# Heads turned in 32x32 blocks on VectorE, and TensorE's attention program written out step by step

**Profiler page.** How to read it: one execution, slowest core, us unless ns; L and a number is a source line. 1 busy time by engine, 2 the same in 40 slices (tenths; PEclk the granted TensorE clock), 3 DMA queues, 4 the chain that set the end, 5 groups by cost and what they waited for, 6 DMA issues and landing times.

```text
span 828.5 us, 27918 instructions
## 1 busy us (share of the span) xinstructions
PE 764.4 (92%) x8512; PEld 551.3 (67%) x8512; DVE 570.9 (69%) x1830; ACT 436.0 (53%) x1032; POOL 488.4 (59%) x718
## 2 busy tenths in 40 slices
PE   4699999999999999999999999998249999999995
PEld 3466666666666666666666666665138888888874
DVE  4767787777877777777777777774657666666542
ACT  3266666666666666666666666655104333333331
POOL 4677677776777667777677776775342443333311
PEclk8799999999999999999999999999659999999999
DMA  5777667776677766787767877672351222222210
GB/s 172 192 188 201 178 169 194 196 202 180 168 194 197 199 192 182 208 206 216 201 185 207 211 211 202 171 189 64 152 188 46 87 79 79 77 77 86 86 33 8
DMA packets 101990, 129.90 MB, mean 157 GB/s; under 512 B 11725, under 2 KB 88551, under 8 KB 101416
## 3 DMA queue, kind: packets, MB, share of 16 engines
q1 hardware_dynamic: 96616, 115.96, 52.1%
q0 software_dynamic: 4480, 12.85, 5.0%
q10 hardware_dynamic: 832, 0.27, 0.2%
HBM read 93.92 MB, written 36.04 MB: 157 GB/s over the span
## 4 chain that ended last, share of the span: by engine, by line
PE 89%; DVE 3%; issue 3%; POOL 2%; DMA 1%; ACT 0%; ACTq 0%; POOLq 0%; DVEq 0%
PE ps L1445 12%; PE ps L1465 11%; PE ps L1235 10%; PE ps L1200 10%; PE ps L1194 9%; PE ps L1251 9%; PE ps L1265 8%; PE ps L1174 5%; PE ps L1286 4%; PE ps L1314 4%; PE ps L1300 2%; PE ps L1289 1%; PE ps L1430 1%; PE ps L1185 1%; PE ps L1307 1%
## 5 line engine op out<-in xcount | busy, mean ns | idle before, releaser
L903 ACT ACTIVATE arena_b<-ps 128x448 f32<-128x448 f32 (+1 forms) x384 | 194.0, 540 | 120.2 <-PE ps L1194 87.4
L1642 DVE CUSTOM_DVE_ANT_0 arena_w<-ps,arena_w 112x375 bf16<-112x375 f32 x256 | 140.2, 548 | 77.5 <-PE ps L1174 72.6
L1642 DVE CUSTOM_DVE_ANT_0 arena_b<-ps,arena_w 112x375 bf16<-112x375 f32 x256 | 139.7, 546 | 0.0
L1200 PE MATMUL ps<-arena_b,arena_w 128*128 128x448 bf16 x384 | 131.4, 357 | 0.4 <-DVE arena_b L1653 0.4
L1194 PE MATMUL ps<-arena_b 128*128 128x224 f16 x768 | 131.7, 260 | 0.0
L1061 ACT ACTIVATE arena_b<-ps,b_sb 128x256 f32<-128x256 f32 (+1 forms) x168 | 63.1, 437 | 128.8 <-PE ps L1445 128.8
L1445 PE MATMUL ps<-arena_b,w_parts 128*128 128x256 f16 (+1 forms) x1008 | 107.4, 257 | 2.1 <-DVE arena_b L1878 1.6
L837 POOL DMA_INDIRECT arena_b<-rows,arena_b x35 | 36.3, 1036 | 111.9 <-DVE arena_b L1909 82.9
L1194 PEld LDWEIGHTS ps<-arena_b 128*128 128x128 f16 x768 | 72.5, 98 | 42.4 <-issue 6.1
L678 POOL TENSOR_TENSOR arena_w<-arena_w 128x448 f16<-128x448 f16 x64 | 65.7, 1047 | 59.0 <-ACT arena_w L928 58.9
L1445 PEld LDWEIGHTS ps<-arena_b,w_parts 128*128 x1008 | 88.5, 97 | 17.0 <-issue 4.2
(11 more groups left out here) (212 smaller groups left out, 1257.3 us busy)
## 6 DMA issues: line engine op xcount, KB each, us to landing
arena_b<-k_spill SPq DMA_DIRECT2D x128, 192.0 KB, 3.9
arena_b<-in_L_ffn_W SPq DMA_DIRECT2D x64, 256.0 KB, 4.6
arena_b<-q_spill SPq DMA_DIRECT2D x128, 112.0 KB, 4.3
k_spill<-arena_b SPq DMA_DIRECT2D x32, 384.0 KB, 2.5
arena_b<-in_ctx SPq DMA_DIRECT2D x32, 375.0 KB, 5.0
arena_w<-in_x SPq DMA_DIRECT2D x64, 112.0 KB, 4.7
q_spill<-arena_w SPq DMA_DIRECT2D x32, 224.0 KB, 2.1
rows<-arena_w SPq DMA_DIRECT2D x32, 224.0 KB, 2.3
```

Source lines behind the costliest of these rows:

```text
L903: nc.scalar.activation(probsT[u % PROB_BUFFERS][0:n], scoreT_bank[c][0:n, 0:QUAD * T], ACT.Exp, scale=1.0 / SCALE_SCORES).then_inc(probs_r ...
L1200: return pe.matmul(scoreT_bank[c][:, 0:QUAD * T], mask_keys[:, quad, c, :], max_rows[par].rearrange("p h t -> p (h t)"), start=start, stop ...
L1642: nc.vector.tensor_tensor_reduce(out=masked_scores[r % 2], in0=shared_bank[r][0:T, 0:S], in1=mask_bias, scale=-1.0, scalar=3.4e38, op0=ALU ...
```

**Old kernel.**

| | before |
|---|---|
| median of 3 runs | 830.5 us (829.02 to 830.7) |
| profiled execution | 830.29 us, span 828.5 us |
| busy: TensorE matmul (PE) | 764.4 us (92%) |
| busy: VectorE (DVE) | 570.9 us (69%) |
| busy: ScalarE (ACT) | 436.0 us (53%) |
| busy: GpSimd (POOL) | 488.4 us (59%) |
| chain that ended last | PE 89%, DVE 3%, issue 3% |
| 100 to 500 us (attention) | PE busy 394.2, DVE 303.4, ACT 259.9 of 400 us; granted clock 1.00 |

**Reference program.**

```python
def xattn(ctx, x, mask):                        # x is layer-normed for q
    qh = split_heads(layernorm(x) @ wq + bq)    # 16 heads, depth 16
    kh, vh = split_heads(ctx @ wk + bk), split_heads(ctx @ wv + bv)
    attn = softmax(qh @ kh.T / 4 + mask * -1e9)
    out = (attn @ vh).transpose(0, 2, 1, 3).reshape(32, 112, 256)
    return out @ wo + bo

x = x + xattn(ctx_1024, x, mask)
xn = rmsnorm(layernorm(x)) * rms_w
e = argmax(softmax(xn @ gate_w.T))              # one expert of 8 for each row
x = x + max(softmax(xn @ gate_w.T)) * (silu(xn @ W1[e] + b1[e]) @ W2[e] + b2[e])
```

**Modification.** The division of the heads no longer goes through TensorE. VectorE turns the P.V result inside blocks of 32x32, out of PSUM, divides, and turns the blocks back, straight into the operand of the output projection. Heads then stand in another order, so the rows of the output weights and the bias of the values are put in that order on the host. ScalarE's two copies and TensorE's six transposes of each batch go. TensorE's attention program is written out for all 35 steps; the loops of the other engines stay.

```diff
--- before.py
+++ after.py
@@ -118,6 +118,12 @@
             for k in range(UNROLL):
                 body(Step(start + k, i, True))
     for s in range(last, B + 3):
+        body(Step(s))
+
+
+def run_straight(body):
+
+    for s in range(B + 3):
         body(Step(s))
 
 
@@ -262,9 +268,9 @@
         masked_scores = [carve("ab"[i], T, (S + 1) // 2).bitcast(BF16)[:, 0:S] for i in range(2)]
         maxima = carve("a", T, P)
         max_rows = [carve("a", P, QUAD * T // 2).bitcast(BF16).rearrange("p (h t) -> p h t", h=QUAD) for _ in range(2)]
-        oT = carve("b", P, 4, T)
-        rden = carve("a", T, H)
-        att = carve("b", T, D)
+        heads = carve("b", P, 2, QUADS * T // 64, 32)
+        rden = carve("a", P, 2, QUADS * T // 64)
+        att = carve("b", P, QUADS * T // 64, 2, DH)
         attT = carve("b", P, DT, T)
         st1 = carve("b", T, 6)
         mv1 = carve("b", T, 2)
@@ -421,12 +427,10 @@
         scoresT_ready = sem("scoresT_ready")
         probs_ready = sem("probs_ready")
         pv_done = sem("pv_done")
-        out_copied = sem("out_copied")
-        heads_ready = sem("heads_ready")
+        heads_turned = sem("heads_turned")
         rden_ready = sem("rden_ready")
         att_ready = sem("att_ready")
-        attT_ready = sem("attT_ready")
-        attT_copied = sem("attT_copied")
+        attT_turned = sem("attT_turned")
         wo_ready = sem("wo_ready")
         x1_ready = sem("x1_ready")
         rows_spilled = [sem("rows_spilled0"), sem("rows_spilled1")]
@@ -944,26 +948,12 @@
                                      bank[0:n, (c % 2) * D:(c % 2 + 1) * D].rearrange("p (h d) -> p h d", h=H),
                                      ACT.Copy, scale=1.0 / SCALE_V).then_inc(values_copied, 1)
 
-            def copy_heads(st):
-                b = st.batch(2)
-                act.wait_ge(pv_done, QUADS * (b + 1))
-                wait_count(act, heads_ready, b)
-                nc.scalar.activation(oT, out_bank[:, 0:4 * T].rearrange("p (g t) -> p g t", g=4),
-                                     ACT.Copy).then_inc(out_copied, 1)
-
             def copy_queries_in(b):
                 act.wait_ge(xnT_ready, b + 1)
                 wait_count(act, queries_ready, b)
                 nc.scalar.activation(xnT, proj_bank[1][:, 0:DT * T].rearrange("p (j t) -> p j t", j=DT),
                                      ACT.Copy).then_inc(xnT_copied, 1)
 
-            def copy_attention(st):
-                b = st.batch(2)
-                act.wait_ge(attT_ready, b + 1)
-                wait_count(act, wo_ready, b)
-                nc.scalar.activation(attT, tail_bank[:, 0:DT * T].rearrange("p (j t) -> p j t", j=DT),
-                                     ACT.Copy).then_inc(attT_copied, 1)
-
             def copy_factor(st):
                 b = st.batch(3)
                 wait_apart(act, ln2_rstd, b + 1, act_passed)
@@ -971,8 +961,6 @@
 
             def step(st):
 
-                if st.exists(2):
-                    copy_heads(st)
                 if st.exists(1):
                     exponentials(st, 0, (0, 1))
                 if st.exists(-1):
@@ -986,8 +974,6 @@
                     exponentials(st, 1, (0, 1, 2))
                 if st.exists(-1):
                     keys_high(st.batch(-1), st.parity(-1), 1)
-                if st.exists(2):
-                    copy_attention(st)
                 if st.exists(0):
                     copy_values(st.batch(0), st.parity(0), 1)
 
@@ -1151,15 +1137,11 @@
                     pe.wait_ge(values_copied, CHUNKS * b + 1)
                     if st.exists(-1):
                         pe.wait_ge(k_low_ready, DT * (b + 1) + 1)
-                    if st.exists(2):
-                        pe.wait_ge(att_ready, st.batch(2) + 1)
                 elif quad == 2:
 
                     pe.wait_ge(values_copied, CHUNKS * b + 2)
                     if st.exists(-1):
                         pe.wait_ge(k_low_ready, DT * (b + 2))
-                    if st.exists(2):
-                        pe.wait_ge(attT_copied, st.batch(2) + 1)
                 else:
 
                     if st.exists(-1):
@@ -1227,7 +1209,7 @@
                 if quad == 0:
                     pe.wait_ge(values_copied, CHUNKS * (b + 1))
 
-                    wait_count(pe, out_copied, b)
+                    wait_count(pe, heads_turned, b)
                 for c in range(CHUNKS):
                     n, u = ROWS[c], CHUNKS * quad + c
                     pe.wait_ge(probs_ready, UNITS * b + u + 1)
@@ -1290,26 +1272,11 @@
                                    start=k == 0, stop=k == DT - 1)
                 mm.then_inc(queries_ready, 1)
 
-            def transpose_heads(st):
-                b = st.batch(2)
-                bank_free(st, 0, 2)
-                wait_count(pe, x1_ready, b)
-                wait_count(pe, gate_added, b)
-                pe.wait_ge(out_copied, b + 1)
-                for g in range(4):
-                    mm = pe.transpose(tail_bank[0:T, g * P:(g + 1) * P], oT[:, g, :], ident[:, :])
-                mm.then_inc(heads_ready, 1)
-
-            def transpose_attention(st):
-                bank_free(st, 1, 2)
-                pe.wait_ge(att_ready, st.batch(2) + 1)
-                for j in range(DT):
-                    mm = pe.transpose(tail_bank[:, j * T:(j + 1) * T], att[:, j * P:(j + 1) * P], ident[0:T, 0:T])
-                mm.then_inc(attT_ready, 1)
-
             def project_attention(st):
                 bank_free(st, 2, 2)
-                pe.wait_ge(attT_copied, st.batch(2) + 1)
+                wait_count(pe, x1_ready, st.batch(2))
+                wait_count(pe, gate_added, st.batch(2))
+                pe.wait_ge(attT_turned, st.batch(2) + 1)
                 for j in range(DT):
                     mm = pe.matmul(tail_bank[0:T, 0:WO_COLS], attT[:, j, :], wo_sb[:, j, :],
                                    start=j == 0, stop=j == DT - 1)
@@ -1330,8 +1297,6 @@
                     project_keys(st, 0)
                 if st.exists(1):
                     scores_transposed(st, 0, (2,))
-                if st.exists(2):
-                    transpose_heads(st)
                 if st.exists(0):
                     project_values(st, 0)
                 if st.exists(1):
@@ -1345,8 +1310,6 @@
                     scores_transposed(st, 1, (1, 2))
                 if st.exists(-1):
                     project_keys(st, 1)
-                if st.exists(2):
-                    transpose_attention(st)
                 if st.exists(0):
                     project_values(st, 1)
                 if st.exists(1):
@@ -1394,7 +1357,7 @@
             project_gate()
             pe.wait_ge(pair_keep_ready, 2)
             pe.wait_ge(out_cleared, 1)
-            run_steps(pe, step)
+            run_straight(step)
 
 
             pe.wait_ge(route_const, N_ROUTE_CONST)
@@ -1660,15 +1623,26 @@
                 nc.vector.tensor_scalar(row_tile[par][:, 0:D], row_tile[par][:, D:], mv2[:, 0:1], ln2, ALU.subtract,
                                         ALU.mult).then_inc(centred_ready, 1)
 
+            def turn_heads(st):
+
+                b = st.batch(2)
+                dve.wait_ge(pv_done, QUADS * (b + 1))
+                nc.vector.transpose(heads.rearrange("p s k w -> p (s k w)"), out_bank[:, 0:QUADS * T]
+                                    ).then_inc(heads_turned, 1)
+
             def divide_heads(st):
+
                 b = st.batch(2)
-                heads = tail_bank[0:T, :].rearrange("p (h w) -> p h w", w=32)
-                dve.wait_ge(heads_ready, b + 1)
-                nc.vector.reciprocal(rden, heads[:, :, DH]).then_inc(rden_ready, 1)
+                dve.wait_ge(heads_turned, b + 1)
+                nc.vector.reciprocal(rden, heads[:, :, :, DH]).then_inc(rden_ready, 1)
                 dve.wait_ge(rden_ready, b + 1)
-                nc.vector.tensor_tensor(att.rearrange("p (h d) -> p h d", h=H), heads[:, :, 0:DH],
-                                        rden.unsqueeze(2).to_broadcast([T, H, DH]), ALU.mult
+                nc.vector.tensor_tensor(att.rearrange("p k s d -> p s k d"), heads[:, :, :, 0:DH],
+                                        rden.unsqueeze(3).to_broadcast([P, 2, QUADS * T // 64, DH]), ALU.mult
                                         ).then_inc(att_ready, 1)
+                dve.wait_ge(att_ready, b + 1)
+                wait_count(dve, wo_ready, b)
+                nc.vector.transpose(attT.rearrange("p j t -> p (j t)"), att.rearrange("p k s d -> p (k s d)")
+                                    ).then_inc(attT_turned, 1)
 
             def add_residual(st):
                 b, par = st.batch(2), st.parity(2)
@@ -1693,12 +1667,12 @@
                 if not st.in_loop and st.base == 0:
                     keys_low(0, 0, 1, scoreT_bank[0])
                     scale_masks()
+                if st.exists(2):
+                    turn_heads(st)
                 if st.exists(-2):
```

(11 more changed lines are left out.)

**Forecast.** The prediction took TensorE to bound the attention, busy for 394.2 of 400 us. From 830.5 us it took 27 us (21 for transposes, 6 for loop turns) and added 3 us for lateness: 806.5 us, stated as 806, range 798 to 816.

**After the run.** The edit saved 2.3% of the run time.

| | before | after |
|---|---|---|
| median | 830.6 us (829.02 to 831.18, 4 runs) | 811.73 us (810.44 to 813.35, 4 runs) |
| ratio | | 0.9773, 95% interval 0.975 to 0.9795 |
| profiled execution | 830.29 us, span 828.5 us | 812.27 us, span 810.5 us |
| TensorE busy (matmul) | 764.4 us, 8512 | 745.8 us, 8320 |
| VectorE busy | 570.9 us | 589.2 us |

The account below looks back on a forecast made before the run.

Parts of the forecast that it names:

- The transposes' term: TensorE's two groups of transposes leave the attention's chain of waits: 0.65 us a step, 21 us over 32 batches.
- The loop's term: TensorE's attention loop: each turn costs an issue gap of 0.52 us, so 12 turns gone save 6 us.
- The allowance for lateness: VectorE's added turns in the attention might end late: 0.1 us a step, 3 us in all, taken off the gain.
- the room that the prediction claimed: VectorE's slack in an attention step: turns of 0.62 and 0.31 us fit, replacing 1.20 us of idling before the third quad's maxima.
- The rival on instruction fetch: TensorE's written-out attention stalls twice a step, 25 us; VectorE's lateness adds 6 us: about 835 us, chance of slower 0.05.

**Why the prediction was right, and what its sum left out.**

The prediction was 806 us (798 to 816), and 811.7 us were measured, 18.9 us less than before in place of 24.5 us.

**The main cause holds.** The change is faster because TensorE, which set the pace of the attention (busy 394.2 of 400 us), lost six transposes a batch to VectorE, which had room. With six transposes of these shapes put back on TensorE, read by nobody, the kernel took 829.5 us and 16.9 us of the gain were gone. The prediction counted ScalarE's two copies for nothing, and little is found for them: they were still left out in that run, whose 31 steps (from the first to the last of TensorE's transposes of the row maxima, one for each of the 32 batches) took 525.9 us, against 528.0 us in the kernel before with only TensorE's program written out. So the copies and the hand-overs between engines together are worth about 2 us, net of what VectorE's turns cost.

**The transposes' term: 21 us said, 17 to 19 us found within the attention.** The prediction took 0.65 us a step from the chain. With the turning alone, and TensorE's loop kept, 31 steps got 18.0 us shorter, 0.58 us a step; with TensorE's program written out in both kernels the turning made them 19.4 us shorter (528.0 to 508.6 us), 0.63 us a step; with the transposes put back they got 17.3 us longer, 0.56 us a step.

**The loop's term: 6 us said, 4.3 us found.** With only the program written out, the kernel before took 4.3 us less (826.9 us, ratio 0.9948, 0.9936 to 0.996). The gaps of 0.52 us at the turns of TensorE's loop, in which it waited for nothing that the profile shows, did go, but the prediction put no price on VectorE's loop, which still turns. TensorE then waits for the first row maxima behind that turn: 1.9 us in 11 waits between 100 and 500 us, both in that kernel and in the changed one. Between 100 and 500 us VectorE's own loop shows 11 or 12 issue gaps of about 0.17 us in these two kernels; that they make the waits is read from the rows, and no run wrote VectorE's program out.

**The allowance for lateness: right in size, and not for its reason.** The prediction took 3 us off because the turns might make VectorE late. With the turning alone, TensorE waited for VectorE only 0.3 us between 100 and 500 us, so that lateness did not come. The 3 us made up for two terms that were said too large, and that the three came out together is luck.

**VectorE had the room that the prediction claimed.** The turn of 128x448 took 0.643 us in the mean where 0.62 was said; the turn of 224 columns took 0.411 us where 0.31 was estimated, a third more. In one step the second turn ended at 312.38 us, and the row maxima of the third group of heads began at 312.45 us with no idle time, where VectorE had waited 1.20 us for TensorE before the change: the division was just in time, as forecast. Of the 24 us that the prediction gave the attention (21 and 6, less 3), 23.3 us were found over the 31 steps between the first and the last transpose of the maxima.

**The step that failed is the end of the attention, which the sum treated like any other step.** The change also moved the division on VectorE behind the centring of the batch before (the subtraction of the mean in its layer norm). In the steady state TensorE's waits show no price for that. In the last batch, the centring waits 4.55 us for GpSimd, which comes to the factor it needs only behind the constants of the routing, and then the division (0.23, 0.39 and 0.41 us), the projection (2.07 us) and the hand-overs between engines follow where they were once hidden behind that wait. From the centring's start to the start of the residual addition behind the projection, 0.33 us became 3.70 us; with TensorE's loop put back into the changed kernel it was 3.69 us. About 0.9 us of it is TensorE's clock: the projection took 1.14 us at a granted clock of 1.00 before, and 2.07 us at 0.50 after, behind 6.85 us in which TensorE was idle. Behind the last batch's transpose of the maxima 5.1 us were lost in all, and this is the main part of the 5.7 us by which the prediction was off. With the division of that one batch put back ahead of the centring the kernel took 809.0 us, 0.0046 of the time before (3.8 us, by intervals that allow some 2 us either way) better than the change as it was, and the stretch shrank from 263.2 to 258.6 us, near the 258.1 us of before.

Of the 5.1 us, 3.4 us are this delay. A further 1.0 us or so lies at the start of the feed-forward layer: 48 matmuls (L1408 in the changed kernel), with two transposes ahead of them, took 6.41 us at a granted clock of 0.82 in the changed kernel, and 5.25 us at 1.00 with the division put ahead (before: 5.39 us at 0.99). The views of two of these stretches (start and end, length, busy time of each engine, granted clock, DMA share, GB/s), first of the changed kernel, then of the one with the division ahead:

```profile
600.60:607.01 6.41, 6.41 (x50) 5.32 (x49) 4.26 (x8) 3.17 (x8) 0.00 (x0) 0.82 0.00 1
```
```profile
598.55:603.80 5.25, 5.25 (x50) 4.67 (x49) 4.26 (x8) 3.27 (x8) 0.00 (x0) 1.00 0.02 5
```

In the changed kernel TensorE was busy for 11.2 of the 37 us before 600 us, at a granted clock of 0.50, that is at 1.2 GHz, and with the division ahead for 9.1 of the 32.7 us before 598 us, also at 0.50. That the division's place decides when the clock rises is not shown, and two other runs speak against it. TensorE's rows of the same 48 matmuls (start, us), with the six transposes put back, where the division stands late, and then in the kernel before with only the program written out, where it stands early:

```profile
618.05 5.42 PE L1413 MATMUL ps<-arena_b,w_parts 128*128 128x256 f16 x48
```
```profile
615.79 6.09 PE L1451 MATMUL ps<-arena_b,w_parts 128*128 128x256 f16 x48
```

The same row is 6.62 us in the changed kernel, 5.42 us with the division ahead and 5.59 us before. So of the 4.6 us by which the stretch shrank, only the 3.4 us of the delay are put down to the division's place; why the clock rises earlier in some of these kernels stays open, with one profile of each. Of the remaining 0.7 us of the 5.1 us, 0.5 us are a longer wait for gathered rows there (1.71 us in place of 1.18 us, by TensorE's timeline), and the cause of that stays open too.

**The rival on instruction fetch did not come.** The prediction's way to a slower kernel was that the longer program would stall for its instructions. The profile's instruction queue moved 1.16 MB in 71 packets in place of 0.61 MB in 37, and TensorE's waits between 100 and 500 us list no issue gap. Nor had the loop's turn been a stall for instructions by the bytes, as this rival took it to be: the bytes are worked out in the last part.

**What to carry to other kernels.**

Where one engine fills the whole step, work taken from it is worth its place on the chain, almost in full, if the engine that takes it on has idle time at just that point of the step; read the idle time in front of the next work that the pacing engine waits for, not the mean busy share. A change of order that is free in the steady state must be read once more in the first and the last steps, where other waits come ahead of the moved work. When a loop is written out on one engine, the loops of its partners still turn, and part of the gap can come back through them: here 1.9 of 5.7 us between 100 and 500 us.

**What the runs showed of the hardware.**

VectorE's turn in blocks of 32x32 on 4-byte data took 643 ns for 128x448 out of PSUM and 411 ns for 128x224 within SBUF: by estimate from these two 1.04 ns for each further column, if the place of the source makes no difference. The Trainium skill's "VectorE: DVE Perf Modes", section "The three transpose paths", says that this path turns 32x32 blocks only. The change fits this, as its heads stand in another order behind the turn and the output weights had to follow; no run here tries a larger block.

The gap at the loop's turn was not a reload of the program. With TensorE's program written out and nothing else changed, the kernel before moved 1.20 MB in instruction packets in place of 0.61 MB: 0.59 MB more for 22 more steps, which is 27 KB a step. Had the loop loaded its two steps anew at each of its turns, it would have moved as many bytes as the written-out program. The Trainium skill's "Runtime: NRT & Kernel Launch", section "Instruction fetch mechanics", says that a taken branch outside the loaded window forces a fetch, and that straight programs are fetched ahead. The second half agrees with the trace (TensorE's waits list no issue gap from 100 to 500 us in the written-out program); by the bytes, no such fetch of the loop's two steps took place at its turns, and what the 0.52 us are made of stays open.

The output projection of the last batch took 1.14 us at a granted clock of 1.00 before the change, where TensorE had been idle for 0.45 us just ahead of it, and 2.07 us at 0.50 behind 6.85 us of idling in the changed kernel. With the division ahead of the centring it took 2.07 us at 0.50 too, behind 2.01 us of idling, hidden there by VectorE's wait.
